# Two layers of attention and mixtures of experts: loops written out, four shared batches first, four planes of sums added by index, weight splits ahead of the gating

### Which function is being tuned?

```python
w, idx = _gate(xf, wg)                       # 4 of 32 experts, from 4 of 8 groups
pos = (jnp.cumsum(oh, axis=0) * oh).sum(-1) - 1
keep = pos < cap
dest = jnp.where(keep, fe * cap + pos, E * cap)
...
xe = xp[buf_tok].reshape(E, cap, DIM)
h = jax.nn.silu(jnp.einsum('ecd,edh->ech', xe, w1)) * jnp.einsum('ecd,edh->ech', xe, w3)
out = jnp.einsum('ech,ehd->ecd', h, w2) * buf_w.reshape(E, cap, 1)
y = jnp.zeros((N + 1, DIM), x.dtype).at[buf_tok].add(out.reshape(E * cap, DIM))[:N]
z = jax.nn.silu(xf @ sw1) * (xf @ sw3) @ sw2
return (y + z).reshape(shape)
```

### What does the change do?

All loops (`each_batch`, `in_steps`) are written out. In the second mixture four shared batches (FIRST) run ahead of the experts and four behind. The rows of the experts are added to their place by the indirect DMA itself, in four planes chosen by the expert (half of the experts, and even or odd); empty slots are sent out of bounds. The planes of the first half are loaded and added to the residual beside the last experts, those of the second half at the end. VectorE makes all low parts of the weights, ahead of the gating of the expert before. The first weights are loaded ahead of the first slots. The core of the diff:

```diff
-ROWS1 = 1 + K1 * N + SPARES * CAP
+PLANES = 4
...
     def each_batch(engine, f):
 
-        f(0, 0)
-        f(1, 1)
-        with engine.Fori(0, B // 2 - 2) as i:
-            f(i * 2 + 2, 0)
-            f(i * 2 + 3, 1)
-        f(B - 2, 0)
-        f(B - 1, 1)
+        for b in range(B):
+            f(b, b % 2)
...
 
-def in_steps(engine, n, stages, unroll=2, first=1):
-
-
-    most = max(lag for lag, _ in stages)
-    first = max(first, (most + unroll - 1) // unroll)
-    last = n // unroll
-
-    def step(s, place):
-        for lag, f in stages:
-            if not isinstance(s, int) or 0 <= s - lag < n:
-                f(s - lag, (place - lag) % unroll)
-
-    for s in range(unroll * first):
-        step(s, s % unroll)
-    with engine.Fori(0, last - first) as i:
-        for place in range(unroll):
-            step(i * unroll + unroll * first + place, place)
-    for s in range(unroll * last, n + most):
-        step(s, s % unroll)
+def in_steps(engine, n, stages, unroll=2, first=1, late=(), late_from=0):
+
+
+    most = max([lag + n for lag, _ in stages] + [lag + m for lag, m, _ in late])
+    for s in range(most):
+        for lag, m, f in [(lag, n, f) for lag, f in stages] + list(late):
+            if 0 <= s - lag < m:
+                f(s - lag, (s - lag) % unroll)
 
...
             nc.gpsimd.iota(c["token_i"][:, 0:NT], pattern=[[P, NT]], base=1, channel_multiplier=1).then_inc(made, 1)
-            nc.gpsimd.iota(c["token_i"][:, NT:], pattern=[[CAP, SPARES], [P, NS]], base=K1 * N + 1, channel_multiplier=1).then_inc(made, 1)
...
-    NZ = 3
+    NZ = 6
+    ADD_LAG, LOAD_LAG, LATE = 22, 24, 6
...
+    FIRST = 4
     start = p.top
-    Z = [p.sb(f"expert_parts{n}", [P, K1, TB, D], fp32) for n in range(NZ)]
+    Z = [p.sb(f"expert_sums{n}", [P, 2, TB, D], fp32) for n in range(NZ)]
...
+            def behind_first(load):
+
+                return lambda e, u: None if isinstance(e, int) and e < NB else load(e, u)
...
-            in_steps(sp, E1, [(1, load_rows), (0, load_weights)], NB)
             for u in range(NB):
-                sp.wait_ge(row_sent[u], E1 // NB * ADDS)
+                load_weights(u, u)
+            for u in range(NB):
+                load_rows(u, u)
+            def load_early(t, u):
+
+                for v in range(NB):
+                    sp.wait_ge(row_sent[v], HALF1 // NB * ADDS)
+                sp.wait_ge(early_added, t + 1)
+                sp.dma_start(early[u], c["parts"][0:2 * N].rearrange("(k t p) d -> t p k d", k=2, p=P)[bass.ds(t, 1)]
+                             .rearrange("o p k d -> (o p) k d")).then_inc(early_loaded[u], 16)
+
+            in_steps(sp, E1, [(0, behind_first(load_weights)), (0, behind_first(load_rows))], NB, late=[(LOAD_LAG, NT, load_early)], late_from=LATE)
             sp.wait_ge(w1_low, E1 + NB)
             sp.wait_ge(w23_low, 2 * (E1 + NB))
 
-            def load_parts(b):
-                for k in range(K1):
-                    at = 1 + k * N + b * S
-                    sp.dma_start(Z[b % NZ][:, k], c["parts"][at:at + S].rearrange("(t p) d -> p t d", p=P)).then_inc(z_loaded[b], 16)
-
-            for b in range(NZ):
-                load_parts(b)
+            def load_parts(b, k):
+                at = (2 + k) * N + b * S
+                sp.dma_start(Z[b % NZ][:, k], c["parts"][at:at + S].rearrange("(t p) d -> p t d", p=P)).then_inc(z_loaded[b], 16)
+
+            for k in (0, 1):
+                for u in (k, k + 2):
+                    sp.wait_ge(row_sent[u], E1 // NB * ADDS)
+                for b in range(NZ):
+                    load_parts(b, k)
             out = d["out"].rearrange("(t p) d -> p t d", p=P)
             for b in range(B):
                 sp.wait_ge(z_added, b + 1)
                 sp.dma_start(out[:, b * TB:(b + 1) * TB], X[:, b * TB:(b + 1) * TB]).then_inc(done, 16)
                 if b + NZ < B:
-                    load_parts(b + NZ)
+                    for k in (0, 1):
+                        load_parts(b + NZ, k)
             sp.wait_ge(done, 16 * B)
 
         @block.gpsimd
         def _(pool):
             R.scatter(pool, B - 1, (B - 1) % 2)
 
-            pool.sem_inc(w1_low, NB)
             pool.sem_inc(y_freed, 2)
 
-            def split(e, u):
-
-                pool.wait_ge(w_high, e * 2 + 1)
-                nc.gpsimd.tensor_tensor(upw[1][u % 2][:, 0], w[u][:, 0], upw[0][u % 2][:, 0].bitcast(fp32), ALU.subtract)\
-                    .then_inc(w1_low, 1)
-
             def add_rows(e, u):
 
-                pool.wait_ge(F.y_copied, e + 1 + 2)
+                pool.wait_ge(F.y_copied, e + FIRST + 1 + 2)
                 pool.wait_ge(meta, (e + 1 + NB) * METAS)
                 if not isinstance(e, int) or e > 1:
                     pool.wait_ge(row_sent[(u - 2) % NB], use_of(e - 2, (u - 2) % NB, NB) * ADDS + ADDS)
...
                 nc.gpsimd.tensor_tensor(hold[:, u:u + 1], one, one, ALU.mult).then_inc(y_freed, 1)
                 for s, (at, n) in enumerate(SLOT_TILES):
                     nc.gpsimd.indirect_dma_start(c["parts"], bass.IndirectOffsetOnAxis(ap=row[u][0:n, s:s + 1], axis=0),
-                                                 ys[u][0:n, s], None, bounds_check=ROWS1 - 1, oob_is_err=False)\
+                                                 ys[u][0:n, s], None, bounds_check=PLANES * N - 1, oob_is_err=False,
+                                                     compute_op=ALU.add)\
                         .then_inc(row_sent[u], 16)
 
-            in_steps(pool, E1, [(0, split), (3, add_rows)], NB, first=2)
+            in_steps(pool, E1, [(3, add_rows)], NB, first=2)
             for b in range(B):
-                pool.wait_ge(z_loaded[b], 16 * K1)
+                pool.wait_ge(z_loaded[b], 32)
                 z = Z[b % NZ]
-                for k in (0, 2):
-                    nc.gpsimd.tensor_tensor(z[:, k], z[:, k], z[:, k + 1], ALU.add).then_inc(z_paired, 1)
+                nc.gpsimd.tensor_tensor(z[:, 0], z[:, 0], z[:, 1], ALU.add).then_inc(z_paired, 1)
...
             def up(e, u):
                 pe.wait_ge(w1_low, e + 1 + NB)
                 pe.wait_ge(w23_low, e * 2 + 1 + 2 * NB)
-                F.up(pe, e, u % 2, lambda part: upw[part][u % 2], CAP)
+                F.up(pe, e + FIRST, u % 2, lambda part: upw[part][u % 2], CAP)
 
             def down(e, u):
                 pe.wait_ge(w23_low, e * 2 + 2 + 2 * NB)
-                F.down(pe, e, u % 2, lambda part: dnw[part][u], SLOT_TILES)
-
+                F.down(pe, e + FIRST, u % 2, lambda part: dnw[part][u], SLOT_TILES)
+
+            def shared(first, n):
+                for s in range(n + 2):
+                    if s < n:
+                        F.up(pe, first + s, s % 2, lambda part: F.shared_parts[part][:, 0:2], S)
+                    if s >= 2:
+                        F.down(pe, first + s - 2, s % 2, lambda part: F.shared_parts[part][:, 2], [(0, P), (P, P)])
+
+            pe.wait_ge(F.shared_low, 1)
+            shared(0, FIRST)
             in_steps(pe, E1, [(0, turn), (1, up), (2, down)], NB)
-            pe.wait_ge(F.shared_low, 1)
-            in_steps(pe, B, [(0, lambda b, u: F.up(pe, E1 + b, u, lambda part: F.shared_parts[part][:, 0:2], S)),
-                             (2, lambda b, u: F.down(pe, E1 + b, u, lambda part: F.shared_parts[part][:, 2], [(0, P), (P, P)]))])
...
-            in_steps(act, E1, [(0, high_slots), (0, high_weights), (1, lambda e, u: F.silu(act, e, u % 2, CAP)),
-                               (1, lambda e, u: F.high_gated(act, e, u % 2, CAP)), (2, copy_y)], NB)
-            in_steps(act, B, [(0, lambda b, u: F.high_x(act, E1 + b, u, XNT[:, :, bass.ds(b * S, S)], S)),
-                              (1, lambda b, u: F.silu(act, E1 + b, u, S)), (1, lambda b, u: F.high_gated(act, E1 + b, u, S))])
+            def shared(first, batches):
+                n = len(batches)
+                for s in range(n + 1):
+                    if s < n:
+                        F.high_x(act, first + s, s % 2, XNT[:, :, batches[s] * S:(batches[s] + 1) * S], S)
+                    if s >= 1:
+                        F.silu(act, first + s - 1, (s - 1) % 2, S)
+                        F.high_gated(act, first + s - 1, (s - 1) % 2, S)
+
+            shared(0, range(FIRST))
+            in_steps(act, E1, [(0, high_slots), (0, high_weights), (1, lambda e, u: F.silu(act, e + FIRST, u % 2, CAP)),
+                               (1, lambda e, u: F.high_gated(act, e + FIRST, u % 2, CAP)), (2, copy_y)], NB)
+            shared(E1 + FIRST, range(FIRST, B))
...
             def split(e, u):
                 dve.wait_ge(w_high, e * 2 + 1)
+                nc.vector.tensor_tensor(upw[1][u % 2][:, 0], w[u][:, 0], upw[0][u % 2][:, 0].bitcast(fp32), ALU.subtract)\
+                    .then_inc(w1_low, 1)
                 nc.vector.tensor_tensor(upw[1][u % 2][:, 1], w[u][:, 1], upw[0][u % 2][:, 1].bitcast(fp32), ALU.subtract)\
                     .then_inc(w23_low, 1)
```

(117 more changed lines are left out.)

### What did one profiled run look like?

How to read it: one execution, slowest core, us unless ns; L and a number is a source line. 1 busy time by engine, 2 the same in 40 slices (tenths; PEclk the granted TensorE clock), 3 DMA queues, 4 the chain that set the end, 5 groups by cost and what they waited for, 6 DMA issues and landing times. The chain is left out here.

```text
span 1227.2 us, 23551 instructions
## 1 busy us (share of the span) xinstructions
PE 955.7 (78%) x6065; PEld 757.0 (62%) x6066; DVE 735.1 (60%) x2318; ACT 498.2 (41%) x1040; POOL 442.7 (36%) x567
## 2 busy tenths in 40 slices
PE   2948999998438999974847986988508999999883
PEld 2836776776315666653735764766306888888783
DVE  3555566675425676756927676686525666666554
ACT  1411444445204444431522643455205666666530
POOL 1030013322412444442411124144443666666633
PEclk9976999999758999996976998899658999999997
DMA  5887978885622333316886776572127666666165
GB/s 192 291 220 163 200 171 194 194 228 200 246 74 95 122 121 122 124 46 191 276 209 148 134 138 151 113 187 112 45 96 218 194 203 209 208 194 201 53 193 159
DMA packets 128853, 203.49 MB, mean 166 GB/s; under 512 B 15436, under 2 KB 93976, under 8 KB 125456
## 3 DMA queue, kind: packets, MB, share of 16 engines
q1 hardware_dynamic: 116464, 172.54, 51.1%
q0 software_dynamic: 10624, 27.80, 6.6%
q10 hardware_dynamic: 1696, 2.36, 0.6%
HBM read 109.98 MB, written 93.72 MB: 166 GB/s over the span
## 5 line engine op out<-in xcount | busy, mean ns | idle before, releaser
L910 DVE TENSOR_REDUCE neg_max<-ps_s 128x2 f32<-128x512 f32 x256 | 171.3, 686 | 89.5 <-PE ps_s L746 79.7
L1058 ACT ACTIVATE probs<-ps_p 128x512 f32<-128x512 f32 x256 | 150.6, 598 | 179.4 <-PE ps_p L774 175.4
L746 PE MATMUL ps_s<-k_stack,q_stack 65*128 65x256 f32 (+1 forms) x512 | 137.4, 369 | 28.0 <-DVE neg_max L910 16.0
L774 PE MATMUL ps_p<-q_stack,k_stack 128*128 128x256 f32 x512 | 127.4, 333 | 0.0
L746 PEld LDWEIGHTS ps_s<-k_stack,q_stack 65*128 65x128 f32 (+1 forms) x512 | 99.6, 218 | 39.1 <-DVE neg_max L910 21.1
L2239 POOL DMA_INDIRECT expert_parts<-ye,sum_row x96 | 105.4, 1098 | 25.2 <-issue 25.2
L774 PEld LDWEIGHTS ps_p<-q_stack,k_stack 128*128 128x128 f32 x512 | 101.2, 198 | 11.2
L1518 POOL DMA_INDIRECT slots_in<-m_xn,slot x96 | 94.8, 988 | 33.7 <-issue 33.7
L1749 ACT ACTIVATE ht<-ps_m0ht,m_ln 128x128 f32<-128x128 f32 x160 | 60.1, 456 | 87.7 <-PE ps_m0ht L1720 87.7
L1712 PE MATMUL ps_m0h<-m_w,xgt 128*128 x160 | 81.9, 636 | 6.2 <-ACT xgt L1742 5.1
L1279 POOL TENSOR_TENSOR m_rstd<-m_var,minus_half 128x2 f32<-128x2 f32 x16 | 11.5, 719 | 205.9 <-DVE m_var L1273 198.0
(11 more groups left out here) (281 smaller groups left out, 2469.0 us busy)
## 6 DMA issues: line engine op xcount, KB each, us to landing
m_w<-in_m_w SPq DMA_DIRECT2D x96, 256.0 KB, 3.6
slots_in<-zero_row SPq DMA_DIRECT2D x8, 2176.0 KB, 10.7
k_stack<-kd SPq DMA_DIRECT2D x96, 128.0 KB, 4.3
q_stack<-qd SPq DMA_DIRECT2D x96, 128.0 KB, 5.9
slots_in<-zero_row SPq DMA_DIRECT2D x40, 272.0 KB
xe<-slots_in SPq DMA_DIRECT2D x32, 272.0 KB, 2.7
kd<-k_parts SPq DMA_DIRECT2D x32, 256.0 KB, 2.6
vd<-v_ones SPq DMA_DIRECT2D x16, 512.0 KB, 3.8
```

The lines of the kernel that those rows point to most:

```text
L746: last = nc.tensor.matmul(bank[:, qt], QS[u][0:rows, n, qt * P:(qt + 1) * P], KS[u][0:rows, n], start=not masked, stop=not masked or qt == ...
L774: last = nc.tensor.matmul(bank[:, kt], KS[u][:, h, kt * P:(kt + 1) * P], QS[u][:, h], start=in_rows and not masked, stop=not masked and in ...
L910: nc.vector.tensor_reduce(NMAX[u][:, :, n], ps_s[n % 2][:], AX.X, ALU.max, negate=True).then_inc(reduced, 1)
L1058: nc.scalar.activation(PT[:, h % NP], ps_p[h % 2][:], ACT.Exp).then_inc(probs_done, 1)
```

### What were the times without the change?

| what | us |
|---|---|
| median of 3 runs (lowest to highest) | 1225.18 (1223.63 to 1231.5) |
| the profiled execution, its own time | 1228.97 |
| its span | 1227.2 |
| TensorE (PE) busy | 955.7 |
| VectorE (DVE), ScalarE (ACT), GpSimd (POOL) busy | 735.1, 498.2, 442.7 |
| first slots turned to the last shared batch's down products | 921.2 to 1199.0 |
| one expert to the next, at 1015.24 and at 1022.45 | 7.21 |
| TensorE busy in 1080 to 1120, granted clock 1.00 | 38.63 |
| last shared batch to the end | 1199 to 1227 |
| instruction packets in the trace (two queues) | 69 |

### What was predicted before the run?

The prediction took the second mixture to be bound by one recurrence per expert through VectorE's weight split, with TensorE binding afterwards. Its terms summed 10 + 20 + 10 - 2 + 8 = 46 us less, so 1179 us, range 1160 to 1202.

### Did it help?

Faster: a run takes 4.6% less time than it did.

The kernel after takes 1170.42 us (median of 4 runs, 1164.55 to 1171.16) against 1224.41 us (4 runs on the same chip): ratio 0.954, 95% interval 0.9498 to 0.9581, about 54 us less. The forecast was 1179, with 1160 to 1202. The profiled execution is the fastest of the four, so its span is 64 us less than that of the trace before (1162.8 against 1227.2 us); that is some 10 us more than the medians show, and a single stage should be read with that in mind.

A forecast was written before the change was run, and what follows sets the result against it.

The forecast's parts named there:

- the planes: End of the kernel: two of four planes added during the experts, halving loads and GpSimd's pair additions there; some 10 us less.
- the sums by index: Second mixture: adding by index slows each row transfer, but expert e waits only for e - 2; 2 us charged once.
- the loops: Second mixture's ring, first mixture's issue gaps and attention loops: writing loops out removes register work; 8 us less together.
- The ring per expert: Second mixture: splitting weights ahead of gating leaves TensorE binding at 6.9 us per expert instead of 7.21; 10 us less.
- Four shared batches into the gap: Second mixture: four batches leave the end for TensorE's 27.3 us wait for first slots; 23 - 3 = 20 us less.
- The risk that was named: Whole kernel: fetching straight code, some 70 more packets holding TensorE 0.9 us each, undoes everything; about 1242 us; slower 0.04.

### Why was the prediction right, and where it was wrong?

The forecast was 46 us less, from five terms: 10 for the experts, 20 for four shared batches moved into the gap ahead of the experts, 10 for the planes, minus 2 for the sums by index, 8 for the loops. The kernel became about 54 us faster (1224.41 to 1170.42 us, ratio 0.954). Direction and range held. The terms for the experts and the loops were too small and the one for the shared batches too large, so that the total came this near is in part luck. Below, "the end" is the time from the last expert's down products to the end of the kernel, and a period is the time from one expert to the next.

**What made it faster.** The main cause is the second mixture. The kernel with only the second mixture changed (loops put back everywhere else) took 1193.0 us where the kernel before took 1226.1: 33 us of the gain by the medians, 31 by the ratio (0.9745), rather more than half. In its trace they come from the experts, 16 us less with a period of 6.84 us instead of 7.18 and a faster start, and from an end of 42 us instead of 66.5, less 7 us for a later start. The rest is the loops: writing them out and changing nothing else took 17 to 19 us off the kernel before, and putting them back outside the second mixture cost the kernel after 23 us.

**The ring per expert: right, and undersized.** The step said that VectorE's split of the next weights closed a ring behind the gating, that is a chain of waits from one expert's products to the next one's, and that TensorE would bind once the split stood ahead. With the splits put back behind the gating the period was 7.75 us and the kernel 34 us slower (1204.0 us). With them ahead it is 6.84 us and TensorE's matmuls have no wait in it. The period was forecast at 6.9. What was missed is the start: the first three periods after the first slots took 20.8 us before and 14.7 us after. Two things are needed for that. With the shared batches first and the old order they took 20.7 us (in the kernel after) and 21.6 us (in the kernel before). With the new order and no shared batch first they took 18.5 us, TensorE's granted clock being 0.50 there and 1.00 in the kernel after. In all the experts gained 17.5 us, not 10.

**Four shared batches into the gap: wrong as a term by itself.** It was given 20 us. Done alone in the kernel before, it changed nothing (ratio 0.9997, interval 0.9975 to 1.0019): the experts began 7.4 us later instead of 3, and the end became only 7.5 us shorter instead of 23, since the load of four planes and the pair additions on GpSimd bound it at once. Taken out of the kernel after, it cost 8 us. The failed step is the assumption that the end follows TensorE through all eight batches and only then the planes. It rested on a misreading: the "last 28 us behind the shared batches" were counted from 1199.0 us, where the down products of the fifth batch end. Behind those of the eighth, which end at 1211.3, lay 15.9 us. Before, the shared batches and the planes ran side by side for most of the end, and taking one of them away uncovers the other: behind the last shared batch lay 30.1 us with only the batches moved, 4.5 us with the whole change made but all eight batches left behind the experts, and 12.4 us with the whole change.

**The planes: about right by themselves, and worth more beside the moved batches.** They were given 10 us, minus 2. With all shared batches behind the experts and the rest of the change kept, the end was 57.6 us instead of the 66.5 of the kernel before, 8.9 us less. With four batches first and the first half of the planes loaded and added at the end again, the end was 54.3 us and the kernel lost 14 us; with both changes the end is 41.8 us. The 30 us forecast for the two together compares with the 16 us that the traces show, 24.7 at the end less 8.4 at the start. So here the forecast was too large, and the other terms made up for it. The loss charged to sums by index could not be told apart from the rest.

**The loops: undersized.** They were given 8 us and brought 17 to 23. The short gaps per tile in the first mixture were the right place: behind the first five, its tiles came every 4.1 to 5.1 us with a long one at almost every fourth, where the loop turns, and now mostly every 4.10, which is 9 to 12 us over the stage. The part not seen at all lies in the second attention, 11 to 14 us: VectorE's only branch back there took 7.3 us until its first instruction ran (757.0 to 764.3 us), TensorE starved and the granted clock fell to 0.54 in the 10 us window behind it. It was one line in the waits of the kernel before, VectorE waiting 7.5 us for "issue" (idle time that nothing in the profile ended), once. All three traces with that loop have the stall, none of the five without it, and in each of the three two instruction packets of 8 KB are fetched inside it.

**The risk that was named did not come.** Straight code, it was said, could be fetched so slowly that it undid everything (1242 us). 109 instruction packets were fetched instead of 69, and the kernel before with only its loops written out was faster, not slower. The one long stall was at a loop's branch, and it went with the loop. The Trainium skill, "Runtime: NRT & Kernel Launch", section "Instruction fetch mechanics", has it that straight code is fetched ahead while the engine works and that a branch breaks this. The traces agree: written out, VectorE has no such gap in this stage; looped, one branch took it 7.3 us with two instruction packets inside the gap. At the same branch in the first attention, with none near, it took 0.4 us.

### What carries over to other kernels?

When two streams share the end of a kernel, work out the end of each by itself before giving a price to removing either: here one move was worth nothing alone and 8 us beside the other. Look in the waits for an engine that once waited several us for "issue" at a loop's branch, look whether instruction packets are fetched in that gap, and count the clock that it costs behind it. In a pipelined ring, put the work that the next item needs ahead of the work that the present item can wait for; it paid 0.9 us per expert, and with TensorE kept busy ahead of the first item it shortened the first steps too. Before using a time "behind" some work, look up when the last piece of that work ended: here the chain had left TensorE 12 us earlier.

### What did the runs show of the hardware?

- The same kind of branch back on the same engine took 0.4 us in one stage (212.2 to 212.6 us) and 7.3 us in another (757.0 to 764.3 us). The three looped traces agree within 0.2 us on the idle time that it caused, and in each two instruction packets of 8 KB start inside it, 3.5 to 4.6 us behind the branch; within 12 us of the short branch none starts. The other four engines took the long one's branch within 0.3 us. The body of the second is the longer one (281 against 222 instructions of VectorE); that this is the reason was not tried.
- An indirect DMA that adds to its rows held GpSimd 1.55 us (mean of 96) where the plain one held it 1.10 us, and landed in 4.6 us (median over the program) instead of 3.6 us. It stayed off the path: in steady state GpSimd still waited 0.9 us for each expert's rows, and from 940 to 1110 us no matmul waited for anything.
- The loop's register instructions for addresses and waits cost next to nothing in the ring of the experts: the period was 7.18 us with them and 7.15 us without.
- TensorE's granted clock at the first experts was 0.50 (the lower of its two levels, from 899 to 908 us) where TensorE had waited for the first slots, and 1.00 where the shared batches had kept it busy; with the weight splits ahead in both, the first three periods took 18.5 and 14.7 us.
